# A conditioned transformer block on eight cores: side work reordered between the score bursts, zero products added, later loads held

## The chip, the cores and the metric

The kernel runs as one program on the 8 NeuronCores of a Trainium2 chip, each with its own 4 of the 32 samples; the cores exchange nothing. The metric is the device time of the slowest core in microseconds.

## The reference

Per sample there are 128 tokens of width 128, 16 heads of 8 columns, and a key mask. `fside` is a second sequence of the same shape, `cond` one vector per sample.

```python
x = rmsnorm(tokens, attn_norm_w)
scale, shift = split(modulation @ film_w.T + film_b)
x = x * (1 + 0.1 * tanh(scale)) + shift
q, k, v = split(x @ qkv_w.T + qkv_b);  q, k = rope(q), rope(k)
tokens = tokens + attn(q, k, v, valid) @ out_w.T + out_b          # self-attention
query, src = rmsnorm(tokens, sq_norm_w), rmsnorm(seq_tokens, s_norm_w)
update = (attn(cq, ck, cv, svalid) @ mha_out_w.T + mha_out_b) * valid_rows
gate = sigmoid(concat([tokens, update]) @ gate_w.T + gate_b)
tokens = tokens + gate * update
g, val = split(rmsnorm(tokens, ffn_norm_w) @ gu_w.T + gu_b)
return tokens + silu(g) * val @ down_w.T + down_b
```

All is float32. Both attentions are exact softmaxes with the maximum of each row subtracted, and the same mask serves both.

## The kernel before

Each engine (TensorE, VectorE, ScalarE, GpSimd, SyncE) has its own program, a straight list in an order written out by hand; engines meet only at semaphores. An engine runs its list in order, so an instruction that waits holds everything behind it.

**Units and bursts.** One attention of one sample is a unit, so a core has 8 units: 0 to 3 the self-attentions of its samples, 4 to 7 the cross attentions. The scores of a unit are made twice: side a with queries on partitions, for the row maxima on VectorE (`maxima`), and side b with keys on partitions, for the exponentials on ScalarE (`exps`), which has the maxima of side a, split into two bf16 parts on GpSimd (`split_tops`), transposed on TensorE (`turn_tops`) and copied by ScalarE (`keep_top`), added by a product. The work is cut into 17 bursts, `burst(k)`. In burst k TensorE makes two of the four banks of side a of one unit (`a_steps`) interleaved with two of the four banks of side b of the unit before (`b_steps`). Each bank begins with a product that writes the mask or the maxima ("the picks", lines 294 and 304), followed by four products per bank (lines 309 and 315). Side a uses the PSUM banks `ps_a`, side b `ps_b`; three banks `ps_g` serve all other products in turn, and `take` waits until the former holder of a bank has been read. `weigh(n, r)` multiplies half of a unit's probabilities with the values (line 339) after the exponentials that it needs; `divide` on VectorE normalises the result and ends in `att`.

**Slots.** After each burst each engine has a list of other work, which is here called the slot of that burst; its content goes by k, and n is (k-4)/2 in even and (k-3)/2 in odd slots. For the self-attention of sample b it is, in the kernel before:

- even slot 2b+4: `divide`, `out_product` (TensorE), `keep_t1` (VectorE, after both maxima), `square_2` (ScalarE, after both exponentials);
- odd slot 2b+5: `mean_square` ("ss2", TensorE), `mean_of` (ScalarE, last in the slot), `root_of` (GpSimd, a power of -1/2), `turn_root` ("r2", TensorE, last in the slot);
- even slot 2b+6: `keep_norm2` (VectorE, first), the query product "cq" (TensorE), `cross_heads` (ScalarE, near the end: four copies, one for each head of a tile);
- burst 2b+7 starts side a of the cross unit b+4 and waits for all four copies.

From slot 12 on the cross units give `update`, `gate_product`, `gate_tanh`, `keep_t2`, `square_3`, "ss3" and "r3" in the same manner, and then the hidden layer (`hidden_units`, `hidden_tanh`, `hidden`) and `down`.

**Start and loads.** SyncE issues the loads in the order of lines 487 to 496: half of x, film's weights, the other half, the identity, the weights of queries and keys, the rotation tables, the value weights, the side tokens, the middle weights and x with features on partitions; later the bias rows and the late weights. ScalarE's queue loads the columns and the mask. TensorE multiplies zeros (`warm_up`, 128x512 products of a zeroed tile, whose result nobody reads) in four places: `WARM_0` ahead of film, `WARM_1` ahead of the transposes of x, `WARM_2` ahead of the values and `WARM_3` ahead of burst 0.

Of the kernel before, what the change touches and what calls it, by code (L numbers as in the profile page):

```python
# [54 lines left out]
WARM_0, WARM_1, WARM_2, WARM_3 = 7, 6, 3, 8  # L55
# [12 lines left out]
def build(nc, x_tok, x_feat, side_tok, mask, tables, cols, w_early, w_mid, w_late, gu_rows, out):  # L68
    with ExitStack() as ctx:
# [138 lines left out]
        def _(pe):  # L208
# [21 lines left out]

            def film():
# [34 lines left out]
            def burst(k):  # L266
# [21 lines left out]
                for n, j in a:  # L288
                    b, rows = n % NB, tile(j)
                    if n == 1:  # L290
                        pe.wait_ge(max_done, (1, 2, NQ + 1, NQ + 2)[j])
                    elif n > 1:
                        pe.wait_ge(max_done, NQ * n + j - 1)
                    pe.matmul(bank_of_a(n, j)[:, :].rearrange("q (h k) -> q h k", h=HT), pick[rows, :],  # L294
# [105 lines left out]
            for p in range(PAIRS):  # L400
                pe.wait_ge(x_normed, p + 1)
                turn(("xm", p), x_n, p * PB, PB, PB)
                if p == 0:
                    rotated(0)
                    rotated(1)
            warm_up(WARM_2)
            pe.wait_ge(wv_s, 16)
            taken(pe, ("xm", 1))
            values("v", xm, we[:, W_V, :])
            warm_up(WARM_3)  # L410
            for k in range(BURSTS):
                burst(k)
                half, even = divmod(k, 2)[0], k % 2 == 0
                if not even:
                    n = (k - 3) // 2
                    if n >= 0:
                        weigh(n, 0)
                    turn_tops(half)
                    if 1 <= n <= NB:
                        pe.wait_ge(sq2_set, n)  # L420
                        mean_square(("ss2", n - 1), sq2[:, of(n - 1)])
# [5 lines left out]
                    if n >= 5:  # L427
                        pe.wait_ge(sq3_set, n - 4)
                        mean_square(("ss3", n - 5), sq3[:, of(n - 5)])
                    if n >= 0:  # L430
                        weigh(n, 1)
                    if 1 <= n <= NB:
                        turn_root(("r2", n - 1), 2, n - 1)
# [3 lines left out]
                n = (k - 4) // 2  # L437
                if k == 0:
# [7 lines left out]
                if 0 <= n < NB:  # L446
                    out_product(n)
                if 1 <= n <= NB:
                    taken(pe, ("r2", n - 1))
                    dense(("cq", n - 1), wm[:, W_CQ, :], norm2[:, of(n - 1)], HT)  # L450
# [12 lines left out]
                if n >= 4:  # L463
                    gate_product(n - 4)
            weigh(7, 0)
            weigh(7, 1)
            a_over[0] = True
            pe.wait_ge(sq3_set, 3)
            mean_square(("ss3", 2), sq3[:, of(2)])
# [16 lines left out]
        def _(sp):  # L486
# [6 lines left out]
            sp.dma_start(we[:, W_V:, :], w_early[:, W_V:, :]).then_inc(wv_s, 16)  # L493
            sp.dma_start(s_in[:, :, :], side_tok).then_inc(s_in_s, 16)
# [12 lines left out]
        def _(pool):  # L507
# [89 lines left out]
            for n in range(2, UNITS):  # L597
                if n == 4:
                    split_gu()
                if 3 <= n <= 6:  # L600
                    root_of(("ss2", n - 3), 2, n - 3)
                if n == UNITS - 1:
# [412 lines left out]
```

## Time and profile before

| | |
|---|---|
| median of 3 runs | 122.79 us (122.64 to 124.45) |
| the profiled execution's own time | 122.87 us |
| its span on the slowest core | 121.1 us (cores 117.9 to 121.1) |
| TensorE matmul busy | 90.8 us, 75% of the span |
| TensorE weight loads busy | 69.8 us, 58% |
| VectorE, ScalarE, GpSimd busy | 51.2, 50.3 and 25.1 us (42%, 42%, 21%) |
| DMA | 3.24 MB, mean 27 GB/s |

The profile is of one execution, on the slowest core. Times in it run from the first instruction of that core; the execution's own time also holds what lies around the span. Matmuls overlap in the pipeline, so a busy TensorE is not one at its peak. The granted clock is the share of TensorE's full 2.4 GHz that it was given; 0.50 is the lower level, 1.2 GHz.

### The profile page before, as it was taken

Reading aid. Unit: us, or ns where it says so; the run is one execution under the profiler, and the core shown is the slowest. Engines: PE = TensorE matmul, PEld = TensorE weight load, DVE = VectorE, ACT = ScalarE, POOL = GpSimd, SP = SyncE. Lnnn points to the kernel's source line nnn. Section 1 sums busy time; section 2 is a strip of 40 time slices with the busy share of each in tenths; the row PEclk is TensorE's granted clock in tenths of the full one; section 3 lists DMA queues with packets and bytes.
Section 4 is the critical chain, followed back from the end, with each engine's and each line's share of the span. In section 5 each row is a group of like instructions: output and inputs, shape, how many; then the busy total and the mean of one; then the engine's idle time right before and its main releaser. Section 6 shows DMA issues by size and latency. Waiting matters only on the chain.

```text
span 121.1 us, 2738 instructions; the slowest of 8 cores (117.9 to 121.1 us)
## 1 busy us (share of the span) xinstructions
PE 90.8 (75%) x1122; PEld 69.8 (58%) x1122; DVE 51.2 (42%) x134; ACT 50.3 (42%) x130; POOL 25.1 (21%) x59
## 2 busy tenths in 40 slices
PE   5457999959989746992982899498698929844872
PEld 2033976749758535581751668476587827643661
DVE  0043270965655481272445427145543244432140
ACT  4236057073586355427427423762452543040010
POOL 6302033099301128101011010111111001211000
PEclk9999999995999998559589755959999985999689
DMA  2285000000270000000000000000000000000000
GB/s 72 41 284 192 0 0 0 5 3 0 33 299 13 5 0 0 5 0 0 5 0 0 0 8 0 0 0 5 0 0 22 5 0 0 27 0 0 22 0 22
DMA packets 2484, 3.24 MB, mean 27 GB/s; under 512 B 412, under 2 KB 1820, under 8 KB 2472
## 3 DMA queue, kind: packets, MB, share of 16 engines
q1 hardware_dynamic: 2184, 2.99, 7.8%
q8 instruction: 9, 0.15, 0.5%
q10 hardware_dynamic: 288, 0.08, 0.5%
q14 instruction: 3, 0.02, 0.1%
HBM read 2.80 MB, written 0.26 MB: 25 GB/s over the span
## 4 chain that ended last, share of the span: by engine, by line
PE 44%; issue 20%; DVE 14%; ACT 8%; POOL 6%; DMA 5%; POOLq 1%; SPq 0%; ACTq 0%; DVEq 0%
PE ps_a L309 6%; DVE top L796 6%; DMA we<-w_early 5%; PE ps_g L253 5%; PE ps_b L229 4%; PE ps_o L339 4%; PE ps_a L385 3%; POOL rt L510 3%; PE ps_a L294 3%; PE ps_g L385 2%; PE ps_g L264 2%; PE ps_g L366 2%; ACT probs L656 2%; PE ps_g L392 2%; PE ps_b L315 2%
## 5 line engine op out<-in xcount | busy, mean ns | idle before, releaser
L796 DVE TENSOR_REDUCE top<-ps_a 128x4 f32<-128x512 f32 x30 | 19.2, 679 | 19.0 <-PE ps_a L309 14.9
L656 ACT ACTIVATE probs<-ps_b 128x512 f32<-128x512 f32 x30 | 16.6, 594 | 24.2 <-PE ps_b L315 21.9
L309 PE MATMUL ps_a<-keys,by_head 32*128 32x128 f32 x240 | 18.8, 298 | 0.0
L315 PE MATMUL ps_b<-by_head,keys 32*128 32x128 f32 x240 | 18.3, 298 | 0.0
L309 PEld LDWEIGHTS ps_a<-keys,by_head 32*128 32x128 f32 x240 | 18.1, 209 | 0.3
L315 PEld LDWEIGHTS ps_b<-by_head,keys 32*128 32x128 f32 x240 | 17.9, 210 | 0.0
L339 PE MATMUL ps_o<-probs,v_pad 128*32 128x128 f32 x256 | 14.3, 365 | 0.2 <-ACT probs L656 0.2
L294 PE MATMUL ps_a<-ones_mask,pick 32*128 32x512 bf16 x30 | 7.0, 412 | 9.4 <-ACT by_head L648 4.8
L229 PE MATMUL ps_b<-warm 128*128 128x512 bf16 x24 | 9.1, 537 | 1.3 <-POOL warm L560 1.3
L339 PEld LDWEIGHTS ps_o<-probs,v_pad 128*32 128x32 f32 x256 | 8.4, 141 | 2.7 <-ACT probs L656 1.0
L510 POOL TENSOR_TENSOR rt<-ms,minus_half 128x1 f32<-128x1 f32 x8 | 4.5, 566 | 24.1 <-ACT ms L667 24.1
L294 PEld LDWEIGHTS ps_a<-ones_mask,pick 32*128 32x128 bf16 x30 | 1.7, 92 | 12.7 <-issue 7.9
L556 POOL CAST top_part<-top 128x16 bf16<-128x16 f32 x8 | 2.0, 254 | 29.0 <-DVE top L796 29.0
L253 PE MATMUL ps_g<-xm,we 128*128 128x128 f32 x32 | 7.0, 397 | 0.7 <-ACT xm L626 0.7
L253 PEld LDWEIGHTS ps_g<-xm,we 128*128 128x128 f32 x32 | 6.2, 295 | 1.4 <-issue 1.3
L304 PE MATMUL ps_b<-top_t,ones_mask 32*128 32x512 bf16 x30 | 6.3, 414 | 0.0
L648 ACT ACTIVATE by_head<-ps_g,cq_bias,col 128x128 f32<-128x128 f32 x16 | 6.0, 456 | 0.0
L392 PE MATMUL ps_g<-hid,wl 128*128 128x128 f32 x24 | 3.4, 283 | 3.5 <-DVE hid L849 3.5
L229 PEld LDWEIGHTS ps_b<-warm 128*128 128x128 bf16 x24 | 3.0, 134 | 4.9 <-issue 2.8
L536 POOL TENSOR_TENSOR t_bias<-t,col 128x128 f32<-128x128 f32 x4 | 1.6, 398 | 19.4 <-DVE t L834 19.4
L385 PEld LDWEIGHTS ps_g<-norm,wl 128*128 128x128 f32 x40 | 5.2, 192 | 0.7 <-DVE norm L839 0.6
L385 PE MATMUL ps_g<-norm,wl 128*128 128x128 f32 x40 | 5.4, 277 | 0.2 <-DVE norm L839 0.2
(142 smaller groups left out, 158.7 us busy)
## 6 DMA issues: line engine op xcount, KB each, us to landing
wl<-w_late SPq DMA_DIRECT2D x1, 960.0 KB, 7.2
x_in<-x_tok SPq DMA_DIRECT2D x2, 128.0 KB, 4.4
we<-w_early SPq DMA_DIRECT2D x1, 256.0 KB, 6.4
s_in<-side_tok SPq DMA_DIRECT2D x1, 256.0 KB, 6.3
wm<-w_mid SPq DMA_DIRECT2D x1, 256.0 KB, 6.4
x_t<-x_feat SPq DMA_DIRECT2D x1, 256.0 KB, 6.6
out<-result SPq DMA_DIRECT2D x4, 64.0 KB, 1.6
we<-w_early SPq DMA_DIRECT2D x1, 128.0 KB, 6.2
```

The source lines that it names most:

```text
L229: pe.matmul(ps_b[k % 2][:, :], warm[:, 0:128], warm[:, :], start=True, stop=True)
L253: mm = pe.matmul(to[:, of(i)], we[:, w, :], xm[:, of(b)], start=True, stop=True)
L294: pe.matmul(bank_of_a(n, j)[:, :].rearrange("q (h k) -> q h k", h=HT), pick[rows, :], ones_mask[rows, of(b)].unsqueeze(1).to_broadcast([QU ...
L304: pe.matmul(bank_of_b(n, j)[:, :], ones_mask[rows, of(b)], top_t[rows, n % 2, :], start=True, stop=False)
L309: mm = pe.matmul(bank_of_a(n, j)[:, of(h)], by_head[ph][rows, b, h, :], keys[ph][rows, of(b)], start=False, stop=h == HT - 1)
L315: mm = pe.matmul(bank_of_b(n, j)[:, of(h)], keys[ph][rows, of(b)], by_head[ph][rows, b, h, :], start=False, stop=h == HT - 1)
L339: mm = pe.matmul(ps_o[32 * c:32 * c + 32, u * 256:(u + 1) * 256].rearrange("p (b r q) -> p r b q", r=2, q=32)[:, r], v_pad[ph][:, b, at:at ...
L385: mm = pe.matmul(to[:, of(j)], wl[:, at + j, :], norm3[:, of(b)], start=False, stop=j == CH - 1)
L510: pool.tensor_tensor(rt[n][:, b:b + 1], ms[n][:, b:b + 1], minus_half[:, 0:1], ALU.pow).then_inc(root_set[n], 1)
L648: act.activation(by_head[CROSS][:, b, h, :], src[:, 0:S], ACT.Identity, bias=cq_bias[:, h:h + 1], scale=col[:, C_HEAD + h:C_HEAD + h + 1]) ...
L656: act.activation(probs[:, n % 2, j * HT * S:(j + 1) * HT * S], bank_of_b(n, j)[:, :], ACT.Exp, scale=SCALE).then_inc(exp_done, 1)
L796: dve.tensor_reduce(top[:, n, HT * j:HT * (j + 1)], bank_of_a(n, j)[:, :].rearrange("p (h k) -> p h k", h=HT), AX.X, ALU.max, negate=True) ...
```

## The change

Each engine keeps its instructions; most stand at other places in its list.

- Sample b's mean square of the second norm goes from the odd slot 2b+5 to the end of the even slot 2b+4. The root's transpose goes from the end of the odd slot to its front, and the query product from the next even slot into the odd one. On ScalarE `mean_of` goes to the front of the odd slot and `cross_heads` to the front of the even slot. On VectorE `keep_t1` and `keep_norm2` go between the two maxima of their slots, `keep_norm2` one slot earlier. On GpSimd the root goes behind the split of the maxima, one unit earlier in the loop.
- The mean square of the third norm goes to the front of its odd slot, ahead of the weighing; in the tail it goes between the two halves of the last weighing. GpSimd's split of the bias rows goes one unit earlier in the loop, behind a root.
- `stay_warm` puts two zero products ahead of the first pick of side a in bursts 1 to 12, into the bank that the pick then starts anew.
- The zero products at the start go from 7, 6, 3 and 8 to 9, 5, none and 3, and the transposes of both halves of x stand ahead of the first two samples' query and key products.
- SyncE waits for the weights of queries and keys and for the rotation tables before it issues the loads of the side tokens, of the middle weights and of x by features.

```diff
-WARM_0, WARM_1, WARM_2, WARM_3 = 7, 6, 3, 8
+WARM_0, WARM_1, WARM_2, WARM_3 = 9, 5, 0, 3
+STAY_WARM, COLD_BURSTS = 2, range(1, 13)
...
+            def stay_warm(to):
+                for _ in range(STAY_WARM):
+                    pe.matmul(to[:, :], warm[:, 0:128], warm[:, :], start=True, stop=True)
...  burst(k), behind the wait for the bank
+                    if k in COLD_BURSTS and j % 2 == 0:
+                        stay_warm(bank_of_a(n, j))
...  TensorE, start
                 turn(("xm", p), x_n, p * PB, PB, PB)
-                if p == 0:
-                    rotated(0)
-                    rotated(1)
-            warm_up(WARM_2)
+            rotated(0)
+            rotated(1)
             pe.wait_ge(wv_s, 16)
-            taken(pe, ("xm", 1))
...  TensorE, odd slots
+                    if 1 <= n <= NB:
+                        turn_root(("r2", n - 1), 2, n - 1)
+                    if n >= 5:
+                        pe.wait_ge(sq3_set, n - 4)
+                        mean_square(("ss3", n - 5), sq3[:, of(n - 5)])
                     if n >= 0:
                         weigh(n, 0)
                     turn_tops(half)
-                    if 1 <= n <= NB:
-                        pe.wait_ge(sq2_set, n)
-                        mean_square(("ss2", n - 1), sq2[:, of(n - 1)])
...
-                    if n >= 5:
-                        pe.wait_ge(sq3_set, n - 4)
-                        mean_square(("ss3", n - 5), sq3[:, of(n - 5)])
+                    if 1 <= n <= NB:
+                        taken(pe, ("r2", n - 1))
+                        dense(("cq", n - 1), wm[:, W_CQ, :], norm2[:, of(n - 1)], HT)
                     if n >= 0:
                         weigh(n, 1)
-                    if 1 <= n <= NB:
-                        turn_root(("r2", n - 1), 2, n - 1)
...  TensorE, even slots: out_product goes to the front, cq leaves, and at the end
+                if 0 <= n < NB:
+                    pe.wait_ge(sq2_set, n + 1)
+                    mean_square(("ss2", n), sq2[:, of(n)])
             weigh(7, 0)
+            pe.wait_ge(sq3_set, 3)
+            mean_square(("ss3", 2), sq3[:, of(2)])
             weigh(7, 1)
             a_over[0] = True
-            pe.wait_ge(sq3_set, 3)
-            mean_square(("ss3", 2), sq3[:, of(2)])
...  SyncE
             sp.dma_start(we[:, W_V:, :], w_early[:, W_V:, :]).then_inc(wv_s, 16)
+            sp.wait_ge(we_s, 16)
+            sp.wait_ge(turns_s, 16)
             sp.dma_start(s_in[:, :, :], side_tok).then_inc(s_in_s, 16)
...  GpSimd
-                if n == 4:
+                split_tops(n)
+                if 2 <= n <= 5:
+                    root_of(("ss2", n - 2), 2, n - 2)
+                if n == 3:
                     split_gu()
-                if 3 <= n <= 6:
-                    root_of(("ss2", n - 3), 2, n - 3)
-                if n == UNITS - 1:
-                    root_of(("ss3", 0), 3, 0)
-                split_tops(n)
                 if n >= 6:
+                    root_of(("ss3", n - 6), 3, n - 6)
                     biased_t2(n - 6)
...  ScalarE, slots
+                if not even and 1 <= n <= NB:
+                    mean_of(("ss2", n - 1), 2, n - 1)
                 if not even and n >= 5:
                     square_3(n - 5)
+                if even and 1 <= n <= NB:
+                    cross_heads(n - 1)
                 for step in b_steps(k)[:1]:
                     exps(*step)
                 if even and n >= 4:
                     update(n - 4)
+                if not even and n >= 5:
+                    mean_of(("ss3", n - 5), 3, n - 5)
...  VectorE, slots
-                for step in a_steps(k):
+                for i, step in enumerate(a_steps(k)):
                     maxima(*step)
+                    if i == 0 and even and 0 <= n < NB:
+                        keep_t1(n)
+                    if i == 0 and not even and 1 <= n <= NB:
+                        keep_norm2(n - 1)
```

## Rows read from the trace of the kernel before

**Rows 1.** Spans and granted clock of the cores: core 1.

```profile
core 1: 117.9 us, clock 0.913
```

**Rows 2.** Windows by stage: stretch, length, each engine's busy us (instructions), clock, DMA.

```profile
0.00:20.08 20.08, 15.11 (x57) 8.86 (x58) 5.81 (x26) 8.96 (x33) 5.88 (x14) 1.00 0.30 89
20.08:37.41 17.33, 15.40 (x238) 12.12 (x239) 11.42 (x27) 8.71 (x22) 7.33 (x17) 0.90 0.19 61
37.41:77.76 40.35, 28.58 (x467) 22.37 (x467) 17.50 (x41) 19.43 (x47) 7.49 (x19) 0.79 0.01 2
77.76:82.83 5.07, 4.72 (x79) 3.61 (x83) 1.87 (x4) 2.31 (x6) 0.94 (x2) 0.66 0.00 0
82.83:121.10 38.27, 26.95 (x290) 22.85 (x289) 14.56 (x36) 10.85 (x25) 3.48 (x8) 0.91 0.03 8
```

**Rows 3.** Timeline, bursts 9 to 11: start us, length us, instructions, idle before.

```profile
57.16 0.39 PE L294 MATMUL ps_a<-ones_mask,pick 32*128 32x512 bf16 x2 [2.33 <-ACT by_head L648]
...
58.70 1.29 DVE L796 TENSOR_REDUCE top<-ps_a 128x4 f32<-128x512 f32 x2 [3.37 <-PE ps_a L309]
58.78 1.09 ACT L656 ACTIVATE probs<-ps_b 128x512 f32<-128x512 f32 x2 [1.72 <-PE ps_b L315]
...
60.06 0.53 PE L360 MATMUL ps_g<-mean_col,sq 128*128 128x1 f32 x2
...
61.13 0.55 POOL L510 TENSOR_TENSOR rt<-ms,minus_half 128x1 f32<-128x1 f32 x1 [5.39 <-ACT ms L667]
...
62.06 0.39 PE L304 MATMUL ps_b<-top_t,ones_mask 32*128 32x512 bf16 x2
...
62.42 0.44 DVE L804 STREAM_TRANSPOSE turned<-ps_o 128x256 f32<-128x256 f32 x1
...
63.51 0.31 DVE L814 STREAM_TRANSPOSE att<-quotient 128x128 f32<-128x128 f32 x1
...
64.92 0.33 DVE L821 SCALAR_TENSOR_TENSOR t<-ps_g,out_bias,x_t 128x128 f32<-128x128 f32 x1
...
65.28 0.31 ACT L671 ACTIVATE sq<-t 128x128 f32<-128x128 f32 x1 [0.75 <-DVE t L821]
...
65.50 1.49 ACT L648 ACTIVATE by_head<-ps_g,cq_bias,col 128x128 f32<-128x128 f32 x4
...
67.09 0.39 PE L294 MATMUL ps_a<-ones_mask,pick 32*128 32x512 bf16 x2 [2.43 <-ACT by_head L648]
```

**Rows 4.** Timeline, TensorE: burst 5 begins, and the weighing behind it.

```profile
37.41 0.39 PE L294 MATMUL ps_a<-ones_mask,pick 32*128 32x512 bf16 x2
...
38.62 0.64 PE L339 MATMUL ps_o<-probs,v_pad 128*32 128x128 f32 x16
```

**Rows 5.** Timeline, TensorE: burst 8, the product behind it, and the last weighing.

```profile
51.43 0.60 PE L294 MATMUL ps_a<-ones_mask,pick 32*128 32x512 bf16 x2
...
53.68 0.80 PE L351 MATMUL ps_g<-att,wm 128*128 128x128 f32 x2
...
100.14 1.94 PE L339 MATMUL ps_o<-probs,v_pad 128*32 128x128 f32 x32
```

**Rows 6.** Timeline, TensorE: film, zero products, transposes, first products, zero products ahead of burst 0.

```profile
7.42 1.02 PE L237 MATMUL ps_g<-col,we 128*128 128x4 f32 x4 [2.93 <-DMA we<-w_early]
...
8.29 2.72 PE L229 MATMUL ps_b<-warm 128*128 128x512 bf16 x6
...
10.81 0.63 PE L244 MATMUL ps_g<-eye,x_n 128*128 128x128 f32 x2
...
12.17 3.75 PE L253 MATMUL ps_g<-xm,we 128*128 128x128 f32 x16 [0.73 <-ACT xm L626]
...
18.26 1.89 PE L229 MATMUL ps_b<-warm 128*128 128x512 bf16 x8
```

**Rows 7.** Windows, one microsecond while loads are queued; columns as in rows 2.

```profile
4.00:5.00 1.00, 0.49 (x2) 0.00 (x0) 0.08 (x1) 0.00 (x0) 0.71 (x1) 1.00 0.23 24
```

**Rows 8.** Timeline, TensorE: the third norm's first mean square.

```profile
80.77 0.53 PE L360 MATMUL ps_g<-mean_col,sq 128*128 128x1 f32 x2
```

More of the change, by code:

```diff
@@ L437, in _ @@
                 n = (k - 4) // 2
+                if 0 <= n < NB:
+                    out_product(n)
                 if k == 0:
@@ L445, in _ @@
                     turn("side", s_n, 0, NB, 1)
[L446 to L450, printed above, removed]
                 if k == 4:
@@ L464, in _ @@
                     gate_product(n - 4)
+                if 0 <= n < NB:
+                    pe.wait_ge(sq2_set, n + 1)
+                    mean_square(("ss2", n), sq2[:, of(n)])
             weigh(7, 0)
+            pe.wait_ge(sq3_set, 3)
+            mean_square(("ss3", 2), sq3[:, of(2)])
             weigh(7, 1)
             a_over[0] = True
-            pe.wait_ge(sq3_set, 3)
-            mean_square(("ss3", 2), sq3[:, of(2)])
             down(1)
@@ L597, in _ @@
             for n in range(2, UNITS):
-                if n == 4:
+                split_tops(n)
+                if 2 <= n <= 5:
+                    root_of(("ss2", n - 2), 2, n - 2)
+                if n == 3:
                     split_gu()
-                if 3 <= n <= 6:
-                    root_of(("ss2", n - 3), 2, n - 3)
-                if n == UNITS - 1:
-                    root_of(("ss3", 0), 3, 0)
-                split_tops(n)
                 if n >= 6:
+                    root_of(("ss3", n - 6), 3, n - 6)
                     biased_t2(n - 6)
-            root_of(("ss3", 1), 3, 1)
+            root_of(("ss3", 2), 3, 2)
             biased_t2(2)
-            root_of(("ss3", 2), 3, 2)
             biased_t2(3)
@@ L741, in _ @@
                                        ).then_inc(taken_sem("ck"), 1)
-                    if 1 <= n <= NB:
-                        mean_of(("ss2", n - 1), 2, n - 1)
-                    if n >= 5:
-                        mean_of(("ss3", n - 5), 3, n - 5)
                     continue
@@ L750, in _ @@
                                    ).then_inc(taken_sem("side"), 1)
+                if 0 <= n < NB:
+                    square_2(n)
                 if k == 4:
                     keep_v("cv", CROSS)
-                if 0 <= n < NB:
-                    square_2(n)
-                if 1 <= n <= NB:
-                    cross_heads(n - 1)
                 if n >= 5:
@@ L893, in _ @@
                 n = (k - 4) // 2 if even else (k - 3) // 2
-                if even and 1 <= n <= NB:
-                    keep_norm2(n - 1)
                 if even and n >= 5:
@@ L913, in _ @@
                                       ).then_inc(taken_sem("ob"), 1)
-                if even and 0 <= n < NB:
-                    keep_t1(n)
                 if k == 6:
```

## The prediction

> **What bounds the kernel now.** I read the cores first: the page's core has the longest span, core 1 is 3.2 us shorter with the same work [rows 1]. The windows by stage come next [rows 2]: the four pairs of bursts from 37.41 to 77.76 take 40.35 us, a third of the span, and no engine fills them: TensorE 28.58 us, VectorE 17.50, ScalarE 19.43, at a granted clock of 0.79, a mix of the levels 1.2 and 2.4 GHz. So a chain bounds these pairs, and the timeline of one of them shows it [rows 3]. The odd burst of 57.16 is followed by sample b's mean square at 60.06, then GpSimd's root at 61.13, and the root's transposed copy has to be on TensorE before the even burst starts at 62.06. Behind that burst VectorE divides (62.42 to 63.82), then come the output product, t1 at 64.92, its square, and only then, at 65.50, ScalarE's four head copies (1.49 us) of the sample whose t1 was made one pair earlier. The next odd burst starts at 67.09, after 2.43 us idle that the trace puts down to those copies. TensorE stands in both slots of every pair, once for the root and once for the head copies: 9.93 us in this pair, on average 40.35/4 = 10.1 us. When TensorE stood long it comes back at the low level: a burst with its first picks takes 1.21 us in [rows 4] and 2.25 us in [rows 5].
>
> **The change, part by part.** The sum is made against the profiled execution, 122.87 us (121.1 us of span and 1.77 around it); the median of the runs is 122.79, so both are one number here.
>
> Start (first burst at 20.08). Two more zero products stand ahead of film's weights; these arrive at 7.4 on this core, and nine products at 0.45 us (2.72/6, both [rows 6]) from 1.3 end at 5.4, so the arrival hides them; if the weights came at 5 they would cost 0.4. Ahead of the first transposes one product goes: 0.45 us, since the transposes at 10.81 follow the products directly. The second pair's transposes, 0.4 us, move into the 0.73 us in which TensorE waits for xm [rows 6]. Three products behind them go, 0.36 to 0.45 each, 1.1 in all, and five of eight ahead of the first burst at 1.89/8 = 0.24, 1.2 in all. Sum 3.1. Against it: values then follow sooner and part of them may still run at the low level, where the sixteen products of 3.75 us [rows 6] ran: eight would take 1.9 instead of 1.0. I take 0.7, about three quarters of that. Start: **-2.4** (ends -1.5 and -3.1).
>
> Later loads. SP now waits for the query and key weights and for the rotation tables before it issues side tokens, middle weights and features. All three are needed long after, and behind the waiting SP stand only the late loads, which wait for GpSimd anyway: no cost, at worst 0.5 us if ScalarE's squares of the side tokens meet late data ahead of the head copies in its queue. Does film come sooner? While the ten loads are queued, the DMA engines are busy 23% of the time [rows 7]: they are not full, so I take 0; the other end is -3.2, core 1's whole advantage [rows 1]. On each DMA engine the descriptors of a queue are consumed in ring order, says the Trainium skill (DMA: Bandwidth & Descriptors, Queues, rings and completion order); by that, loads issued later on film's queue stand behind it anyway, and the sum stays at 109.3 where the other end would make it 106.1. The trace of before cannot show which, as it holds only the one order of issue.
>
> First bursts (20.08 to 37.41). Two zero products stand ahead of bursts 1 to 4, 0.47 us a burst. Burst 1 waits for VectorE's maxima and then for the transposed maxima of burst 0's rows, which covers them; bursts 2 to 4 are on the path: +1.4 at the high level, +2.7 at the low one. If the products keep the clock up here, they give back what the mean 0.90 [rows 2] hides: at half speed for a fifth of 17.33 us, 1.7. Also burst 5 now waits for the mean square that ends slot 4; the value product of the cross attention lies beside most of it, no more than 0.3, an estimate from the mean square's own time. Term: **+1.5** (ends -0.2 and +3.0).
>
> Pairs 5 to 12. I rebuild one pair at the high level, from T = 0, when the second weighing ends. Even slot: zeros 0.47 and burst 1.21 [rows 4] end at 1.68; VectorE's division (1.40, [rows 3]) lies beside them. The output product, half of the 0.8 that it takes with its hand-over in [rows 5], ends at 2.1. VectorE now takes its first maxima (half of 1.29) and then t1, 2.4 to 2.75. ScalarE has the head copies of 1.49 at the front: their product is issued ahead of the second weighing, so they run from -0.3 to 1.2 under the burst and cost nothing; if the burst were shorter they would delay the exponentials by their rest. Exponentials (1.09) end at 2.85, the square at 3.15, the mean square at 3.5. Odd slot: zeros and burst, 3.5 to 5.2. From mean square to root's end now takes 60.06 to 61.68, 1.62 us [rows 3], so the new root stands at about 4.9, under the burst; GpSimd has the split of the maxima ahead of it, which has its input at 3.4. Transposed root 5.4, first weighing 5.9 (a half of the last unit's takes 0.97 at the low level, 1.94/2 [rows 5]), transposed maxima 6.2. VectorE: first maxima 5.9, norm2 6.25. Query product 6.65; second weighing, exponentials having ended at 6.35, 7.2. That is 7.2 us a pair, and the fourth is 0.5 shorter because gate and update end its even slot instead of the mean square: 28.3 instead of 40.35, **-12.05**. The binding step is then TensorE's own queue, with 0.3 us of slack to the root. Where the zeros lie on the path (0.2 of 0.47 in even slots, all in odd ones) they cost 0.7 us a pair, counted above. GpSimd's five operations for the bias rows move behind unit 3's root and have until the next odd burst: nothing. Ends: -13 if zeros cost only half; the other end is in the rivals.
>
> Burst 13 (77.76 to 82.83). The mean square of the third norm, at 80.77 [rows 8], moves ahead of both weighings, so the root (1.62 behind it) lies beside them. Burst 1.3, wait for the gate's square to 1.65, product 0.25, first weighing and maxima 0.8, second weighing behind the exponentials to 3.6, root's transpose 0.3: 3.9 instead of 5.07, **-1.1**.
>
> After 82.83: burst 14's chain (hidden units, tanh, gate) is as before. In the tail a mean square that waits for a square now stands between the two halves of the last weighing (1.94 for both), so at most one half, 0.97, and what follows it, comes later: **+0.5** (ends 0 and +0.97).
>
> Sum: -2.4 + 0 + 1.5 - 12.05 - 1.1 + 0.5 = -13.55, so 109.3 us.
>
> **Rivals.** (a) The loads do come sooner: up to 3.2 us for the slowest core, half of it likelier, 107.7. For it: film's weights, the second load in SP's queue, land only at 7.42 [rows 6]. Against: the idle DMA engines of [rows 7].
>
> (b) The waits that remain still drop the clock in part of the pairs: the even slot has TensorE idle from 2.1 to 3.2, waiting for the square. A pair all at the low level is: zeros 0.9, burst 2.25, output 0.8, t1 and square 0.65, mean square 0.55; zeros, burst 3.15; root 0.45, weighing 0.97, maxima 0.55, query 0.6, weighing 0.97: 11.9 us. One or two pairs of four there: 114 to 118.7. Against: bursts 4 to 5 ran as densely as the new pair and were at the high level [rows 4], and new idle stretches are 1.1 us where the present ones reach 2.43.
>
> (c) Slower: the same price in all four pairs. The place is the even slot's end, where the whole TensorE queue now waits for VectorE and ScalarE behind products that do nothing; the point from which it decides is about 10.1 us a pair, that is 62% of the pairs' time at the low level ((10.1-7.2)/(11.9-7.2)). All of it: 4 x 4.7 = 18.8 us over the forecast, and 1 more in the first bursts: 129.
>
> (d) It doesn't do what it says: root or norm2 are later than rebuilt (GpSimd's split ahead of the root), TensorE waits again where it did, and the pairs only lose the head copies' 2.4 us: four times 2.4 less zeros 0.7 each, -6.8; with the other terms 114.5.
>
> **How the numbers follow.** Forecast 0.47; (a) 0.22; (b) 0.16; (d) 0.1; (c) 0.05. The time is the forecast's, 109.3. Range: below, (a) with the first bursts' good end, 105.8; above, to (d) and the one-pair case of (b) with an uncertain end, 116; outside lie the two-pair case of (b), (c) and a little at both ends, under 0.2. Faster by over 2%, about what a measurement of this kernel can tell from no change, holds all cases but (c) and a worse (b): 0.93; within 0.03; slower 0.04.
>
> **What would show it.** Right: burst to burst about 7.2 us a pair, granted clock near 1.00 from burst 4 to 13, no wait of the odd burst's picks for head copies, root done under the odd burst, first burst near 17.7, mean square waiting about 1 us for the square in the even slots. Wrong: zero products of 0.43 to 0.45 us in the pairs (b, c), the transposed root's product waiting for GpSimd (d), film's weights landing well before 7 (a), or pairs shorter than the chain from the division to the mean square and back.

## The result, and the profile after

The changed kernel takes 110.41 us, the median of four executions (109.86 to 110.66), where the kernel before took 122.9 in the same session: a ratio of 0.896, with a 95% interval of 0.884 to 0.908. It is faster. The forecast was 109.3 us with a range of 105.8 to 116. The profiled execution took 110.66 us, and its span is 108.9 us on core 0, so 12.2 us of span have gone, where the sum said 13.55. Some executions of each kernel have one die at a lower granted clock and take some per cent longer: the ratios below leave them out, the medians do not, and the profiles of seven experiments are of such executions, so their stage lengths are used where the cores, or other profiles, agree.

The view of the cores comes first, as in [rows 1]; here are two of the eight.

```profile
core 0: 108.9 us, clock 0.920
...
core 7: 104.5 us, clock 0.984
```

Both run the same list on data of the same shape. Core 7 is 4.4 us shorter at a higher clock, and that difference returns below.

The windows by stage, with the cuts of [rows 2] at the same places of the program (start, burst 0, burst 5, burst 13, burst 14, end); columns as there:

```profile
0.00:17.24 17.24, 14.06 (x49) 8.55 (x49) 5.81 (x26) 7.59 (x27) 4.55 (x14) 1.00 0.50 104
17.24:35.71 18.47, 16.63 (x244) 12.31 (x247) 11.49 (x27) 10.71 (x29) 8.66 (x18) 0.91 0.18 58
35.71:64.94 29.23, 25.08 (x478) 17.79 (x484) 17.69 (x41) 18.81 (x45) 7.14 (x18) 1.00 0.01 3
64.94:68.51 3.57, 3.39 (x77) 2.56 (x77) 1.88 (x4) 2.50 (x7) 1.29 (x4) 1.00 0.02 5
68.51:108.90 40.39, 28.70 (x287) 24.28 (x289) 14.49 (x36) 10.95 (x25) 3.32 (x8) 0.83 0.03 7
```

On core 0 the trace lacks the record of the first of the two zero products ahead of burst 5, and of several later bursts. The cut at 35.71 is that product's weight load, and the four pairs are then as long on core 0 as on the other seven cores, 29.2 us.

Against [rows 2] the lengths of the five stages stand so:

| stage | before | after | change | forecast |
|---|---|---|---|---|
| start to burst 0 | 20.08 | 17.24 | -2.84 | -2.4 |
| bursts 0 to 4 | 17.33 | 18.47 | +1.14 | +1.5 |
| four pairs, 5 to 12 | 40.35 | 29.23 | -11.12 | -12.05 |
| burst 13 | 5.07 | 3.57 | -1.50 | -1.1 |
| burst 14 to the end | 38.27 | 40.39 | +2.12 | +0.5 |

In the pairs the granted clock went from 0.79 to 1.00. In the last stage it went the other way, from 0.91 to 0.83, and there the kernel became slower. The page's two cores show less of that than the rest: over the cores the last stage has a median of 37.2 us before and 40.9 after, 3.6 more. The granted clock in 40 slices of the span shows two places, a dip in the slot of burst 2 and low stretches from about 84 us on (9 is full speed, 5 the lower level):

```profile
PEclk9999999976999999999999999999999556995569
```

One new pair in the timeline, to be read against [rows 3]. The odd slot begins with zero products at 43.06 and the next pair at 50.40, so this pair is 7.34 us long. The even slot begins at 46.90, where the weight load of a zero product without a record stands; the 0.16 us of idle time shown at 47.11 is that gap in the records.

```profile
42.81 0.38 PE L368 MATMUL ps_g<-mean_col,sq 128*128 128x1 f32 x2 [0.91 <-ACT sq L676]
...
43.06 0.59 PE L235 MATMUL ps_a<-warm 128*128 128x512 bf16 x2
...
43.57 0.56 POOL L517 TENSOR_TENSOR rt<-ms,minus_half 128x1 f32<-128x1 f32 x1
...
44.80 0.32 PE L374 MATMUL ps_g<-eye,rt 128*128 128x128 f32 x1
...
46.55 1.50 ACT L653 ACTIVATE by_head<-ps_g,cq_bias,col 128x128 f32<-128x128 f32 x4
...
47.11 0.38 PE L235 MATMUL ps_a<-warm 128*128 128x512 bf16 x1 [0.16 <-issue]
...
49.34 0.34 DVE L826 SCALAR_TENSOR_TENSOR t<-ps_g,out_bias,x_t 128x128 f32<-128x128 f32 x1
...
49.79 0.31 ACT L676 ACTIVATE sq<-t 128x128 f32<-128x128 f32 x1
...
50.16 0.38 PE L368 MATMUL ps_g<-mean_col,sq 128*128 128x1 f32 x2 [1.03 <-ACT sq L676]
50.40 0.59 PE L235 MATMUL ps_a<-warm 128*128 128x512 bf16 x2
```

The root runs from 43.57 to 44.13, under the burst, and its transposed copy follows at 44.80 without an idle bracket: TensorE did not wait for it. The head copies run from 46.55 to 48.05, under the even burst, and nothing waits for them. What is left per pair is one wait of about 1 us for the square. The list of TensorE's waits in the pairs (us in total, times, longest) has nothing else of size (the four of 0.2 us ahead of zero products are again missing records):

```profile
PE ps_g L368 <- ACT sq L676: 3.0, 3, 1.0
PE ps_a L235 <- issue: 0.6, 4, 0.2
PE ps_g L380 <- ACT upd L682: 0.5, 1, 0.5
```

The page's chain of waits says the same: TensorE now holds most of it. Here is the line before, then after.

```profile
PE 44%; issue 20%; DVE 14%; ACT 8%; POOL 6%; DMA 5%; POOLq 1%; SPq 0%; ACTq 0%; DVEq 0%
PE 62%; ACT 12%; DVE 9%; issue 6%; DMA 6%; POOL 1%; POOLq 1%; ACTq 0%; DVEq 0%
```

The stage that lost, in TensorE's timeline on the page's core:

```profile
84.71 0.80 PE L378 MATMUL ps_g<-t,wl 128*128 128x128 f32 x2 [2.18 <-DVE hid L850]
...
85.87 1.08 PE L347 MATMUL ps_o<-probs,v_pad 128*32 128x128 f32 x16
...
87.39 0.59 PE L368 MATMUL ps_g<-mean_col,sq 128*128 128x1 f32 x2 [0.44 <-ACT sq L692]
...
87.91 1.08 PE L347 MATMUL ps_o<-probs,v_pad 128*32 128x128 f32 x16
...
88.92 2.08 PE L400 MATMUL ps_a<-hid,wl 128*128 128x128 f32 x8
...
90.78 0.42 PE L374 MATMUL ps_a<-eye,rt 128*128 128x128 f32 x1
```

TensorE stands 2.18 us for the hidden units and comes back at the low level: the gate's first product (two records) takes 0.80 us. On core 7, behind a wait of 2.19 us, it takes 0.49. Half a weighing takes 1.08 us (0.64 in [rows 4]), and the root, ready at 88.90, gets its transposed copy only at 90.78, behind the second half and the down product, both slow.

### The profile page after: what moved, and what is told of

Its sections match the earlier page's. It is cut to its first block, busy times and chain, and to the rows that moved or that the text cites. A ratio compares the mean times of both kernels' runs of the same rounds, so it can differ in the third digit from the quotient of the medians.

```text
span 108.9 us, 2760 instructions; the slowest of 8 cores (104.5 to 108.9 us)
## 1 busy us (share of the span) xinstructions
PE 87.9 (81%) x1128; PEld 65.5 (60%) x1139; DVE 51.3 (47%) x134; ACT 50.6 (46%) x130; POOL 25.0 (23%) x59
## 4 chain that ended last, share of the span: by engine, by line
PE 62%; ACT 12%; DVE 9%; issue 6%; DMA 6%; POOL 1%; POOLq 1%; ACTq 0%; DVEq 0%
PE ps_a L317 11%; PE ps_o L347 8%; DMA mask_u<-mask 6%; PE ps_g L393 6%; ACT probs L661 6%; PE ps_a L235 5%; PE ps_g L259 5%; PE ps_a L302 4%; PE ps_a L400 3%; PE ps_g L270 3%; PE ps_g L368 3%; DVE top L801 2%; PE ps_g L332 2%; PE ps_b L323 2%; PE ps_g L374 2%
## 5 line engine op out<-in xcount | busy, mean ns | idle before, releaser
L801 DVE TENSOR_REDUCE top<-ps_a 128x4 f32<-128x512 f32 x30 | 20.0, 684 | 15.1 <-PE ps_a L317 13.1
L661 ACT ACTIVATE probs<-ps_b 128x512 f32<-128x512 f32 x30 | 16.8, 593 | 17.1 <-PE ps_b L323 14.7
L317 PEld LDWEIGHTS ps_a<-keys,by_head 32*128 32x128 f32 x240 | 16.6, 196 | 0.3
L323 PEld LDWEIGHTS ps_b<-by_head,keys 32*128 32x128 f32 x240 | 16.6, 195 | 0.0
L347 PE MATMUL ps_o<-probs,v_pad 128*32 128x128 f32 x256 | 11.2, 296 | 0.0
L563 POOL CAST top_part<-top 128x16 bf16<-128x16 f32 x8 | 2.0, 255 | 34.2 <-DVE top L801 31.1
L393 PE MATMUL ps_g<-norm,wl 128*128 128x128 f32 x56 | 8.5, 300 | 0.8 <-DVE norm L844 0.4
L393 PEld LDWEIGHTS ps_g<-norm,wl 128*128 128x128 f32 x56 | 8.0, 211 | 1.6 <-DVE norm L844 1.4
L235 PE MATMUL ps_a<-warm 128*128 128x512 bf16 x16 | 5.8, 406 | 1.8 <-ACT top_t L667 0.8
L400 PE MATMUL ps_a<-hid,wl 128*128 128x128 f32 x24 | 4.3, 336 | 3.5 <-DVE hid L854 3.5
L368 PE MATMUL ps_g<-mean_col,sq 128*128 128x1 f32 x16 | 3.2, 267 | 4.0 <-ACT sq L676 3.0
L400 PEld LDWEIGHTS ps_a<-hid,wl 128*128 128x128 f32 x24 | 3.7, 237 | 4.3 <-issue 4.3
L850 DVE SCALAR_TENSOR_TENSOR hid<-hid,ps_g 128x512 f32<-128x512 f32 x4 | 2.7, 686 | 7.5 <-ACT hid L696 7.5
L696 ACT ACTIVATE hid<-ps_g 128x512 f32<-128x512 f32 x4 | 2.4, 602 | 8.3 <-PE ps_g L393 8.3
L809 DVE STREAM_TRANSPOSE turned<-ps_o 128x256 f32<-128x256 f32 x8 | 3.6, 448 | 5.5 <-PE ps_o L347 5.5
```

The costliest lines, as they stand in the source:

```text
L235: pe.matmul(to[:, :], warm[:, 0:128], warm[:, :], start=True, stop=True)
L317: mm = pe.matmul(bank_of_a(n, j)[:, of(h)], by_head[ph][rows, b, h, :], keys[ph][rows, of(b)], start=False, stop=h == HT - 1)
L323: mm = pe.matmul(bank_of_b(n, j)[:, of(h)], keys[ph][rows, of(b)], by_head[ph][rows, b, h, :], start=False, stop=h == HT - 1)
L347: mm = pe.matmul(ps_o[32 * c:32 * c + 32, u * 256:(u + 1) * 256].rearrange("p (b r q) -> p r b q", r=2, q=32)[:, r], v_pad[ph][:, b, at:at ...
L368: pe.matmul(to[:, 0:1], squares, mean_col[:, :], start=True, stop=True).then_inc(done, 1)
L393: mm = pe.matmul(to[:, of(j)], wl[:, at + j, :], norm3[:, of(b)], start=False, stop=j == CH - 1)
```

## The experiments

All were timed beside the kernel before, whose medians were 123.9 to 124.9 us in these sessions, so ratios to it compare best. Unless it is said otherwise, an experiment starts from the changed kernel. Stage lengths are read on every core at the bursts' first products.

**The change again, as a control.**

> The changed kernel itself, as the measure for the runs beside it on the same chip: ratio to the kernel before 0.89 to 0.91. Both theories expect the same here; if it lay at 0.88 or below, the differences that the first runs showed for the tail and the zero products would be partly the chip's.

It took 110.33 us (110.18 to 111.36), a ratio of 0.888 [0.880, 0.895].

**The tail's order.** The mean square goes back behind both halves of the last weighing, and with that into a bank of `ps_a`, as before.

```diff
             weigh(7, 0)
-            pe.wait_ge(sq3_set, 3)
-            mean_square(("ss3", 2), sq3[:, of(2)])
             weigh(7, 1)
             a_over[0] = True
+            pe.wait_ge(sq3_set, 3)
+            mean_square(("ss3", 2), sq3[:, of(2)])
```

> The changed kernel with one thing undone: in the tail the mean square of the third norm stands behind both halves of the last weighing again, in a bank of the other pool as before. Theory: the stretch from burst 16 to the end is 30.2 us after against 28.1 before because the transposed root now stands behind the second half of the weighing and behind the down product (root done 9.6 us after burst 16, transposed only at 12.1; before 10.5 and 10.7). Then the root's transpose comes back to within 0.3 us of the root, the tail loses 1.4 to 2.1 us, and the time is 108.3 to 109.0 us. Rival: the tail is longer because TensorE runs at the low level there (clock 0.83 from burst 14 on against 0.91 before) and the order matters little; then the time stays within 0.5 us of 110.4.

It took 108.62 us, a ratio of 0.874 [0.867, 0.880]: 1.7 us less than the control; the two intervals just part. From burst 16 to the end five cores needed 27.9 to 28.9 us, two 30.6 and one 32.6, where six of the change's eight needed 30.2 to 31.1. The medians are 27.0 before, 30.6 in the change and 28.5 here, so the tail is where the change lost, and undoing this one step gives most of it back. The cores' scatter says that the clock is in it too, which the last but one experiment takes apart.

**The zero products of the bursts taken out.**

```diff
-STAY_WARM, COLD_BURSTS = 2, range(1, 13)
+STAY_WARM, COLD_BURSTS = 0, range(1, 13)
```

> The changed kernel without the two zero products ahead of bursts 1 to 12, all else kept. Theory of the prediction: the new order alone keeps the clock up, so the zeros only cost what lies on the path, 0.7 us a pair and 1.4 us in the first bursts: pairs of 6.6 us at a granted clock near 1.00, and 106 to 107.5 us in all. Rival: the zeros hold the clock; without them TensorE falls to the low level in some slots, pairs take 8 us and more, and the time is 112 to 118 us.

It took 107.68 us, a ratio of 0.865 [0.858, 0.872]: 2.7 us less than the control. The four pairs took 26.07 us on every core, and the clock did not fall; here core 0:

```profile
34.81:60.88 26.07, 21.90 (x465) 17.05 (x465) 17.50 (x41) 19.39 (x45) 7.21 (x18) 1.00 0.01 3
```

The new order keeps the clock up without them; in the pairs they only cost (29.22 - 26.07)/4 = 0.79 us a pair, with 29.22 the usual length with them. In bursts 0 to 4 they cost and protect a little: without them three cores took 16.8 us, three 17.4 to 17.5 and two 18.8 to 18.9, by the length of slot 2 (4.1, 4.7 to 4.8 and 5.8 us); in the change six cores took 17.5 at full clock, and two 18.3 to 18.4. In the profiles of the new start, 21 of 32 cores with these products and 8 of 24 without them were at full clock in this stage.

**SyncE's two waits taken out.**

```diff
-            sp.wait_ge(we_s, 16)
-            sp.wait_ge(turns_s, 16)
```

> The changed kernel without SyncE's two waits ahead of the loads of side tokens, middle weights and features. Theory: the loads at the start do not wait for the later ones; film's weights, the mask and the second half of x land as late as after the change, first burst at 16 to 17.3 us, and the time stays within 0.5 us of 110.4. Rival: the later loads hold the first ones back; then the mask and the second half of x land 0.5 to 1.5 us later, the first burst starts that much later, and the time is 111 to 112.

It took 111.19 us, a ratio of 0.895 [0.886, 0.903], the control's within the intervals. Burst 0 began at 15.1 to 17.6 us, median 16.6; with the waits at 14.7 to 17.3, median 16.4. The waits move nothing.

**The zero products alone**, in the kernel before.

```diff
+STAY_WARM, COLD_BURSTS = 2, range(1, 13)
...
+                    if k in COLD_BURSTS and j % 2 == 0:
+                        stay_warm(bank_of_a(n, j))
```

> The kernel before with only the two zero products ahead of bursts 1 to 12, in the old order and with the old start. Theory: the old pairs are a chain through the root and the head copies with TensorE waiting ahead of the zeros; the zeros add up to 0.5 us a burst to that chain and give back what the low level costs (granted clock 0.79 in 40.35 us of pairs, and 0.66 in burst 13's slot): the pairs end at 37 to 41 us, the time at 120 to 124 us. Rival: the clock is most of the gain and the order little; then the pairs fall to 33 us or less and the time to 116 or less.

It took 126.21 us, a ratio of 1.013 [0.999, 1.028]: no gain, and more likely a small loss. In the pairs, cores 6 and 7:

```profile
35.00:75.18 40.18, 26.69 (x485) 18.77 (x483) 18.06 (x43) 19.13 (x48) 7.72 (x19) 0.96 0.01 2
```

```profile
34.89:76.91 42.02, 29.70 (x485) 21.20 (x482) 18.05 (x43) 19.45 (x48) 7.69 (x19) 0.88 0.01 2
```

In this order two zero products ahead of a burst neither hold the clock on all cores nor gain back what they cost.

**Tail put back and zero products out**, the two losses together (the first two diffs of this section).

> The changed kernel with the old tail and without the zero products in the bursts. Theory: the tail's reordering and the zeros are separate losses (ratios 0.8735 and 0.8651 alone, against 0.896 with both in), in different stretches, so they add: ratio 0.835 to 0.85, pairs of 6.55 us at the high level, 28 us from burst 16 to the end. Rival: the tail's length hangs on the clock that it starts with, and the clock on the zeros; then the old tail without zeros gains less than 1% over 0.8651.

It took 105.56 us (104.61 to 108.52), a ratio of 0.844 [0.838, 0.851]. The two add: 1.7 + 2.7 = 4.4 us, and 4.8 were measured. On two cores, 0 and 5, slot 15 took 6.8 instead of 4.5 us, as on one core of the next kernel. Core 0 here, first across the end of slot 14 into slot 15, then on to the end of slot 15:

```profile
63.30:67.40 4.10, 2.89 (x31) 2.42 (x29) 2.11 (x5) 1.82 (x5) 0.53 (x2) 1.00 0.00 0
67.40:73.00 5.60, 5.36 (x50) 4.00 (x49) 0.29 (x1) 2.08 (x5) 0.91 (x2) 0.50 0.02 5
```

**Zero products in the tail's waits**, added to the kernel just shown: they stand where TensorE would wait anyway.

```diff
             gate_product(3)
+            warm_up(8)
             down(2)
...
             mean_square(("ss3", 3), sq3[:, of(3)])
+            warm_up(4)
             turn_root(("r3", 3), 3, 3)
             hidden_units(3, 0)
             hidden_units(3, 1)
+            warm_up(3)
             down(3)
```

> As the run beside it (old tail, no zeros in the bursts), with zero products in the waits of the tail alone: eight ahead of sample 2's down product, four ahead of the last root's transpose, three ahead of the last down product. Theory: they lie in waits of 2.6, 1.1 and 0.9 us for VectorE and GpSimd, so they cost nothing where the level is high (0.22 each), and they keep the level up: the two groups of eight hidden products in front of the end take 1.05 us instead of 2.1 and 1.4, the time falls by 1 to 2 us (ratio 0.825 to 0.835). Rival: the level at the end is set by stretches that these products don't reach, or they run at 0.43 and delay the products behind them; then the time is the same or up to 1.5 us longer.

It took 104.28 us, a ratio of 0.837 [0.831, 0.842], whose interval overlaps the last one's, so the stage decides: from burst 16 to the end every core needed 25.9 to 26.8 us, where they had scattered from 26.9 to 32.6.

**The old start**, in the kernel with the tail put back and no zero products in the bursts.

```diff
-WARM_0, WARM_1, WARM_2, WARM_3 = 9, 5, 0, 3
+WARM_0, WARM_1, WARM_2, WARM_3 = 7, 6, 3, 8
...
                 turn(("xm", p), x_n, p * PB, PB, PB)
-            rotated(0)
-            rotated(1)
+                if p == 0:
+                    rotated(0)
+                    rotated(1)
+            warm_up(WARM_2)
...  and without SyncE's two waits
```

> The changed kernel with old tail, no zeros in the bursts, and the old start: zero products 7, 6, 3 and 8, the first samples' products between the two groups of transposes, loads without waits. It shows what the new order between the bursts brings alone. Theory: the start is a term of its own of 2.4 us, so this is 2 to 3 us above the kernel with old tail and no zeros (ratio 0.855 to 0.87), with the first burst at 18 to 20 us. Rival: the eight and the three products that the new start drops kept the level up for the first bursts; then bursts 1 to 5 are shorter here by as much as the start is longer, and the two kernels lie within 1 us.

One of its five executions counts for a ratio. It took 108.51 us against 105.56, 2.95 us more, without an interval. In the profile burst 0 began at 17.4 to 19.5 us, median 18.7, where it had begun at 13.2 to 16.2, median 15.8: 2.9 us again. The other kernels with the new start have medians of 15.9 to 16.8 here, so by this reading the start is worth 1.9 to 2.9 us.

**Zero products in the remaining waits**, added to the kernel with those in the tail: in slot 1 around the transposed maxima, and in slots 14 and 16 behind the exponentials.

```diff
+                    if k == 1:
+                        pe.wait_ge(max_done, NQ)
+                        warm_up(2)
                     turn_tops(half)
+                    if k == 1:
+                        warm_up(3)
...
+                if n >= 5:
+                    pe.wait_ge(exp_done, NQ * (n + 1) + 2)
+                    warm_up(5 if n == 5 else 8)
                 if n >= 4:
                     gate_product(n - 4)
```

> The run with zero products in the tail's waits, with more of them in other waits: two ahead of and three behind the first transposed maxima (slot 1), five ahead of the gate product in slot 14 and eight in slot 16. Theory: a zero product pays where TensorE waits for another engine anyway and the level falls behind that wait: burst 2 to burst 3 took 5.8 us on four cores (1, 4, 5 and 7) and 4.1 to 4.9 on the others, slot 15 took 6.8 instead of 4.5 us on one core. With products in those waits every core takes about 4.1 and 4.5 us there, and the time falls by 0.8 to 2 us from 104.3, to a ratio of 0.82 to 0.83. Rival: the level is decided elsewhere, or the products delay what follows by what they take; then the time stays within 0.5 us of 104.3 or grows by up to 1.5 us.

It took 101.44 us (100.52 to 101.78), a ratio of 0.815 [0.797, 0.833]: the fastest of all, and faster than both kernels. Bursts 0 to 4, the pairs and the tail on core 0:

```profile
16.74:33.54 16.80, 15.41 (x244) 11.46 (x244) 11.45 (x27) 10.75 (x29) 8.81 (x19) 1.00 0.19 63
33.54:59.62 26.08, 21.91 (x466) 17.06 (x466) 17.51 (x41) 19.40 (x45) 7.21 (x18) 1.00 0.01 3
73.38:99.30 25.92, 20.62 (x188) 15.03 (x187) 9.57 (x24) 6.42 (x15) 1.86 (x4) 1.00 0.04 11
```

All eight cores show these three lengths to within 0.1 us. Once the clock stays up, the scatter of the cores is gone from everything but the start.

**VectorE's two steps put back behind both maxima**, which lengthens the chain to the square and to norm2.

```diff
-                for i, step in enumerate(a_steps(k)):
+                for step in a_steps(k):
                     maxima(*step)
-                    if i == 0 and even and 0 <= n < NB:
-                        keep_t1(n)
-                    if i == 0 and not even and 1 <= n <= NB:
-                        keep_norm2(n - 1)
+                if even and 0 <= n < NB:
+                    keep_t1(n)
+                if not even and 1 <= n <= NB:
+                    keep_norm2(n - 1)
```

> The changed kernel with VectorE's order undone: t1 and norm2 stand behind both maxima of their slot again, not between them. Theory: in an even slot the square, the mean square and with them the next odd burst wait for t1, in an odd slot the query product and the second weighing wait for norm2; each comes one maximum later, 0.64 to 0.69 us, less 0.1 to 0.3 of slack in the odd slot, so a pair takes 8.3 to 8.7 us instead of 7.35 and the time rises by 3.5 to 5 us, to 114 to 115.5. Rival: TensorE's own queue bounds the pairs (bursts, zeros and weighings), and VectorE has slack; then the pairs stay at 7.35 to 7.5 us and the time within 1 us of 110.4.

It took 117.81 us, a ratio of 0.948 [0.932, 0.964], some 7.5 us more than the control. A pair took 8.47 us at the high level, and the four 34.0 to 35.2 on the cores; two slots of core 5, the second with the clock down:

```profile
47.56:51.60 4.04, 2.49 (x47) 1.74 (x43) 2.85 (x7) 2.43 (x6) 0.52 (x2) 1.00 0.00 0
51.60:56.85 5.25, 5.25 (x79) 3.63 (x79) 1.54 (x3) 2.23 (x6) 0.55 (x1) 0.67 0.02 3
```

```profile
50.62 0.34 DVE L826 SCALAR_TENSOR_TENSOR t<-ps_g,out_bias,x_t 128x128 f32<-128x128 f32 x1
...
51.35 0.38 PE L368 MATMUL ps_g<-mean_col,sq 128*128 128x1 f32 x2 [1.55 <-ACT sq L676]
...
51.60 0.59 PE L235 MATMUL ps_a<-warm 128*128 128x512 bf16 x2
```

The wait for the square is 1.55 us here, 0.91 to 1.03 in the change, and in the burst behind it the clock fell although zero products stand at its front. At the high level the pair is 1.12 us longer, 0.53 in the even slot and 0.6 in the odd one, for a maximum of 0.64 to 0.69 us put ahead in each. So the rival falls: VectorE's chain through t1 and norm2 binds both slots to within about 0.1 us. The pairs give 4.8 of the 7.5 us. The rest I can only place: in this profile slot 15 is at 6.0 us on six cores, and bursts 0 to 4 take 18.0 to 18.9 us.

**The change's tail order with the clock kept up**: the fastest kernel, with the mean square again between the two halves.

```diff
             weigh(7, 0)
+            pe.wait_ge(sq3_set, 3)
+            mean_square(("ss3", 2), sq3[:, of(2)])
             weigh(7, 1)
             a_over[0] = True
-            pe.wait_ge(sq3_set, 3)
-            mean_square(("ss3", 2), sq3[:, of(2)])
```

> The kernel with zero products in TensorE's waits (101.44 us, tail from burst 16 to the end 25.9 us on every core), with one thing put back as the change has it: the third sample's mean square between the two halves of the last weighing. Theory: the change's tail is long because of the clock, not because of the order; on the one core of the changed kernel that stayed at 1.00 for most of its tail, the tail took 27.69 us, 0.2 to 0.8 over the 26.9 to 27.5 of the cores before that did. So with the clock kept up the order costs at most 0.8 us: 101.4 to 102.3 us, tail 25.9 to 26.7. Rival: the order itself costs the 2 us and more that putting it back gave in the changed kernel (108.62 against 110.33 us): 103.2 to 104 us, tail near 28, with the granted clock as high as in the kernel compared.

It took 102.29 us, a ratio of 0.833 [0.826, 0.839]; that interval touches the one of the kernel compared, so the verdict is the tail's own length, here core 0:

```profile
72.51:99.10 26.59, 20.66 (x188) 15.01 (x187) 9.36 (x24) 6.42 (x15) 1.86 (x4) 1.00 0.04 10
```

All cores need 26.6 us, against 25.9 without the edit: at the high level the order costs 0.7 us, not 2. The rival falls.

**The clock alone, in the kernel before**: zero products only where TensorE waits for the head copies, in none of the change's places.

```diff
                         else:
+                            pe.wait_ge(max_done, NQ * n - 1)
+                            for _ in range(7):
+                                pe.matmul(bank_of_a(n, 0)[:, :], warm[:, 0:128], warm[:, :], start=True, stop=True)
                             taken(pe, "ck")
```

> The kernel before with seven zero products in the waits of TensorE for the head copies, ahead of the first burst of each cross unit (the idle 2.4 us of every pair, so off the path), and nothing else. It asks how much of the pairs' gain the clock alone is worth in the old order. In the kernel before, an odd slot of the pairs at the high level takes 4.13 us and an even one 5.04, 9.17 a pair, and about three odd slots per core take 5.2 to 5.6 us at the low level. Theory (most of the gain is the chain, the rest the clock): bursts 5 to 13 fall from 40.3 to 36.5 to 37.5 us on all cores, granted clock 0.97 and up there, and the time to 0.965 to 0.98 of the kernel before. Rival 1 (the clock was most of it): pairs near 30 us, 0.92 or less. Rival 2 (zero products do not hold the clock): 40 us and a ratio of 0.99 to 1.01.

Of its six executions two count for a ratio, 119.25 and 120.09 us, where three of the kernel before took 122.53 to 124.19: 0.972 by the medians, too few for an interval. The four pairs took 36.4 us on all cores, at full clock (core 0):

```profile
34.84:71.26 36.42, 27.86 (x496) 19.53 (x496) 17.27 (x41) 19.09 (x47) 7.50 (x19) 1.00 0.01 2
```

That is just below the first theory's 36.5 to 37.5, and both rivals fall: the clock was not most of the gain, and zero products do hold it when they stand in the wait.

## Why the prediction was right, and where it was not

The time and the sign were right, 110.41 us against 109.3. That it came so near is in part luck: the pairs gave 0.9 us less than forecast and the last stage lost 1.6 more, while the start, the first bursts and burst 13 came out 1.2 us better between them. The steps one by one:

**The pairs (-12.05; measured -11.12): the order is right, the binding step is not.** 7.2 us a pair were rebuilt, and 7.34 are in the timeline; the root is done under the odd burst and the head copies run under the even one, as worked out. The fourth pair is 0.16 us shorter than the others, not 0.5. The prediction called TensorE's own queue the binding step. But TensorE still waits about 1 us for the square in each even slot, which the rebuilt pair itself contains, and VectorE's steps put back lengthen both slots: what binds the even slot is the chain from the division over t1 to the square, and in the odd one norm2 has about 0.1 us to spare. The experiments split this gain, which the prediction had left in one sum. The old order at full clock takes 36.4 us, so the clock that was lost there was 40.35 - 36.42 = 3.93; the new order without zero products takes 26.07, so the order is worth 10.35; the zero products take back 29.23 - 26.07 = 3.16. -3.93 - 10.35 + 3.16 gives the -11.12. The forecast counted 0.7 us a pair for the zero products; the runs show 0.79.

**Where the clock falls: misread.** The prediction has TensorE come back at the low level when it stood long. In [rows 3] the first picks behind 2.33 and 2.43 us of idle time take 0.39 us, the high level's length. In the slot of 57.16 the fall came later, behind those picks, and the slow burst of [rows 5] began behind only 0.3 us of idle time. The windows of these two, before, show mean clocks of 0.65 and 0.50:

```profile
57.16:62.06 4.90, 4.67 (x78) 3.44 (x80) 1.29 (x2) 1.84 (x4) 0.55 (x1) 0.65 0.01 3
51.43:53.68 2.25, 2.25 (x38) 1.94 (x37) 1.56 (x5) 0.00 (x0) 0.00 (x0) 0.50 0.00 0
```

**Start (-2.4; -2.84): right.** The old start in an otherwise new kernel costs 1.9 to 2.9 us. On the page's two cores 1.1 of it is film's product (7.42 in [rows 6], 6.29 after), but over the cores that product starts at 4.8 to 7.4 before and 5.3 to 7.2 after, so this is scatter; the medians of burst 0 are 18.9 and 16.4.

**Later loads (0): right**, and rival (a) was wrong: without SyncE's waits the start is the same to 0.2 us. The Trainium skill (DMA: Bandwidth & Descriptors, Queues, rings and completion order) has each DMA engine consume a queue's descriptors in ring order, so that loads issued later stand behind film's in any case; these two starts, 16.6 and 16.4 us, agree with it.

**First bursts (+1.5; +1.14): the number was nearly met on the page's core and the step is only half right.** At full clock this stage takes 16.80 us without the zero products and 17.50 with them, so they cost 0.7 and not 1.4. Six cores of eight show that 17.50, which is +0.2 against the median of 17.32 before, when no core was at full clock here; on core 0 another 0.9 us comes from a slot 2 whose clock fell, the dip in the slices. The zero products are not safe against that.

**Burst 13 (-1.1; -1.50): right.** In the old order at full clock this slot took 4.12 us, so about 0.9 of the change on the page's core is clock (5.07 to 4.12) and 0.55 is order.

**After 82.83 (+0.5; +2.12): the term that was mis-sized**, beyond both of its ends (0 and 0.97). It counted one half of a weighing that the mean square's followers stand behind, and took the clock of that stage as unchanged. The first part is right: at full clock the order costs 0.7 us. The rest, 1.4, is clock. Over the cores, with medians of 37.2 and 40.9 us, the clock's part is 2.9. Core 7 of the change, at 0.94 from burst 16 on, needs 27.69 us; core 0, at 0.77, needs 30.20:

```profile
76.81:104.50 27.69, 17.06 (x165) 14.46 (x164) 9.36 (x24) 6.42 (x15) 1.86 (x4) 0.94 0.04 10
```

```profile
78.70:108.90 30.20, 20.12 (x163) 16.92 (x164) 9.49 (x24) 6.42 (x15) 1.87 (x4) 0.77 0.03 9
```

In both orders TensorE stands over 2 us ahead of this place and may come back at the low level. Before, it then has 32 products of the weighing in one piece, in the change 16, a wait of 0.44 us, and the other 16, and the low level lasts longer. That it is the broken piece that keeps the clock down is argued from these rows; what was shown is that putting it back gives 1.7 us, and that the same order costs 0.7 when zero products keep the clock up.

**The other rivals.** (d) did not happen: root and norm2 were in time. (b) and (c), the clock falling in the pairs, did not happen, but the kernel was nearer to them than I had thought: with 0.5 to 0.6 us more in the wait for the square (1.55 us) the clock fell in some slots. My argument against (b), that the new idle stretches are 1.1 us where the old ones reach 2.43, held; the zero products, on which I partly relied, do not prevent it.

## What to carry to other kernels

Moving each wait's producer one stage earlier was worth 10 us in the pairs here; zero products on TensorE's path gave nothing there, while the same products in waits that exist anyway kept the clock at 1.00 in the stages shown and lengthened none of them. A moved step is to be priced at both levels of TensorE's clock, as what stands behind it may be slow when it comes back from a wait. And before a term is called met, it is worth reading it on all cores: one core's number can be right through two errors.

## What the runs showed that I had not expected

- One list of instructions gave two lengths for the same slot on different cores of one execution: 4.5 to 6.8 us for slot 15, 4.1 to 5.8 for slot 2, and 27.7 to 31.1 for the change's tail. In the fastest kernel these are 4.5, 4.1 and 25.9 on all eight. What decides between the two on a core stays open.
- In the new order the clock stayed at 1.00 through all four pairs on all cores, without any zero products, over idle waits of 0.4 and 0.8 us in each pair.
